# Reordering the end of attention and the first feed-forward block of an AdaLN layer

## The chip, the cores and the metric

The kernel runs on one core of one Trainium2 chip. The metric is the device time of one execution in microseconds, the median of several runs.

## The reference

The input x has 2 sequences of 4096 tokens with 512 features. Six modulation rows (shift, scale and gate, for the attention and for the feed-forward) come from a small product of silu(c) and wmod. Then, with fp32 throughout:

```
h = layernorm(x) * (1 + ca) + sa
prev = h shifted by one token;  lin(m, W) = (h + (prev - h) * m) @ W.T
r, a, g = sigmoid(lin(..));  k = tanh(lin(..));  v = lin(..)
decay = exp(-softplus(lin(x_w, W_w)));  u = a * k * v
state_t = state_{t-1} * decay_t + u_t;  mixed_t = r_t * state_t
mn = groupnorm(mixed, 16 heads of 32) * gn_w + gn_b
x = x + ga * (mn * g @ W_out.T + b_out)
h = layernorm(x) * (1 + cb) + sb
x = x + gb * (relu(h @ W1 + b1) @ W2 + b2)
```

## The kernel before, in words

**Tiling.** The 8192 tokens are 16 blocks of 512 (`TOK`). First all 16 blocks run through attention, whose output goes to DRAM (`o`), then all 16 through the feed-forward. In both halves block 0 is written out by hand, blocks 1 to 14 are a hardware loop (`Fori`), and block 15 is again by hand. Every fp32 product is split into high and low parts (`fp32r`) and takes three matmuls of 128x512 (`split_product`, L61). TensorE (PE) has 720 matmuls a block, 336 in attention and 384 in the feed-forward.

**Attention.** A block has six projection phases in the order w, k, a, v, r, g (`PROJ`); each takes four input pieces of 128 features, so pieces 0 to 23. A piece is scaled by ScalarE (ACT, `scale_prev`), mixed by VectorE (DVE, `mix_piece`), rounded to its high part by ACT (`hi_piece`) and reduced to its low part by DVE (`lo_piece`, L1013), and feeds 12 matmuls. Six PSUM banks are used in turn: `bank_free` (L525) lets PE write a bank again once its old content has been read, so the r phase needs the v products (`use_v`, L1030) and the g phase the r gates. Before the g phase PE does the output projection of the block before (`output`, L589), into two further banks that ACT copies out (`copy_output`). DVE multiplies a and v into u, scans it along the tokens (`scan`, L1036), multiplies by r (`use_r`), transposes 32x32 blocks (`turn`, L1055) and does the group norm (`group_sum`, `group_center`, `group_variance`, `group_scale`) with ACT's squares and POOL's power (`group_rstd`, L1403); the result is gated, split and projected during the next block.

**The norm of the next block** runs alongside: DVE takes the stats and the moments (`layer_norm_moments`, L986, six small instructions) and sets the modulation row (`set_current`, L974), POOL computes rstd (`layer_norm_rstd`, L1395), ACT normalises (`layer_norm`, L724), DVE transposes blocks of rows (`turn_rows`, L999), SyncE (SP) exchanges the rows by 16 transfers (`exchange_rows`, L405) and ACT modulates into hT (`modulated`, L704).

**The last attention block** (`last_body`, DVE L1286, ACT L868) prepares feed-forward block 0 instead: DVE adds a bias row to x (`bias_first`), joins x with the attention output of block 0 (`join_first`, L1276), takes the stats, and later splits the modulated hT into h_hi and h_lo (`split_h`, L1259). Weights W1 and W2 are loaded into the slots of used projection weights; ACT rounds them (`weight_hi`), DVE subtracts (`part_lo`).

**The feed-forward** has 16 iterations j of 128 hidden features. In each, PE does `up(j)` (12 matmuls) and `down(j - 2)` (12 matmuls, four token tiles of three); ACT applies relu, DVE rounds (`hidden_hi`, L1715), POOL subtracts (`hidden_lo`, L1770). In block 0 a function `alongside(j)` of each engine adds what is left of attention: the last block's group norm, gating and output projection (before `up` of j = `OUTPUT_AT`), and the weight splits. The next block's join, norm and transposes stand at fixed iterations of DVE (`JOIN_AT`, `LN_AT`, later by `LATER` in block 0). At the end of a block DVE adds the bias to the four sums (`sum_out`), scales them and adds x (`scale_sum`, L1726).

**Order.** Nothing is scheduled by a planner: each engine runs its own program in the order written, and semaphores hold it where it needs another. All transfers stand in SP's queue, in order.

Of the kernel before, what the change touches and what calls it, by code (L numbers as in the profile page):

```python
# [26 lines left out]
P = 128  # L27
D = 512
# [23 lines left out]
ACT_OUT = PIECES - KC  # L52

# [138 lines left out]
def attention(nc, ctx, x, o_out, gate_dram, mixes, w_proj, w_out, b_out, gn, cT_in, wmod, w1_view,  # L192
# [66 lines left out]
    g_eps = sb("g_eps", [P, RUNS])  # L259
    state = sb("state", [P, KC])  # L260
# [69 lines left out]
    gate_used = sem("gate_used")  # L330
    scanned = sem("scanned")
# [55 lines left out]
    def sync(sp):  # L387
# [86 lines left out]
        def load_w2(q):  # L474
            sp.dma_start(w_raw[:, KC + q], w2_view[:, q * KC:(q + 1) * KC, :])\
              .then_inc(w2_in[q], 16)
# [28 lines left out]
        load_w2(3)  # L505
# [11 lines left out]
        load_w2(2)  # L517
# [123 lines left out]
    def scalar(act):  # L641
# [26 lines left out]
        def out_of_psum(i, m, outputs):  # L668
# [3 lines left out]
            for o in outputs:  # L672
# [31 lines left out]
        def modulated(b, chunks):  # L704

            act.wait_ge(current_set, b + 1)
# [161 lines left out]
        def last_body(i):  # L868
# [39 lines left out]
            out_of_psum(i, 5, (0, 1))  # L908
            out_of_psum(i, 5, (2, 3))
# [4 lines left out]
        def alongside(j):  # L914

            if j < KC:
                group_affine(last, j)
            if j == 0:
                weight_hi(act, w1_in[2], w_raw[:, 2], w_hi[:, 2], f_hi_set)
            elif j == 2:  # L920
                weight_hi(act, w2_in[1], w_raw[:, KC + 1], w_hi[:, KC + 1], f_hi_set)
            elif j == 3:
                y_hi_chunk(last, 0)
            elif j == 4:
                y_hi_chunk(last, 1)
                y_hi_chunk(last, 2)
                y_hi_chunk(last, 3)
                weight_hi(act, w1_in[3], w_raw[:, 3], w_hi[:, 3], f_hi_set)
            elif j == 5:
                for s in range(SUB):  # L930
                    copy_output(last, s)
            elif j == 6:
                weight_hi(act, w2_in[3], w_raw[:, KC + 3], w_hi[:, KC + 3], f_hi_set)
            elif j == 8:
                weight_hi(act, w2_in[2], w_raw[:, KC + 2], w_hi[:, KC + 2], f_hi_set)
# [3 lines left out]
    def vector(dve):  # L939
# [34 lines left out]
        def set_current(b):  # L974

            if not (isinstance(b, int) and b == 0):
                dve.tensor_scalar(keep_now[:], keep[:, bass.ds(b, 1)], 1.0, None, ALU.mult)
            source = modulation[:, 1, 0] if isinstance(b, int) and b == blocks \
                else modulation[:, 0, b // per_batch]
            dve.tensor_scalar(current[:], source, 1.0, None, ALU.mult)\  # L980
               .then_inc(current_set, 1)
# [43 lines left out]
        def use_a(i, c):  # L1025
            dve.wait_ge(act_out, 5 * KC * i + 2 * KC + c + 1)
            dve.tensor_tensor(u[:, c, :], u[:, c, :], gates[:, c % GATE_RING], ALU.mult)\
               .then_inc(gate_used, 1)

        def use_v(i, c):  # L1030
            dve.wait_ge(proj_step, output_done(i, V_AT, c))
            dve.wait_ge(gate_used, 2 * KC * i + c + 1)
# [3 lines left out]
        def scan(i, c):  # L1036
# [3 lines left out]
            wait(dve, state_kept, KC * (i - 1) + c + 1)  # L1040
# [3 lines left out]
            dve.wait_ge(scanned, KC * i + c + 1)  # L1044
# [833 lines left out]
```

## Time and profile before

| | us |
|---|---|
| median of 3 runs | 2691.05 |
| lowest and highest run | 2689.17, 2691.8 |
| the profiled execution, its own time | 2687.76 |
| span of the profiled execution | 2685.7 |
| TensorE busy in that span | 2647.8 |

The times of instructions below count from the start of the span. In a timeline a row is: start, length, engine, line, operation, output and inputs with their shapes, how many were merged, and in brackets the idle time before it and what ended that. An instruction's length overlaps the next one's start, so distances between starts say more than lengths.

### The profile page before, as it was taken

What the parts mean: (1) busy time and instruction counts of PE and PEld (TensorE: products, weight loads), DVE (VectorE), ACT (ScalarE), POOL (GpSimd) and SP (SyncE); (2) the same over time, 40 slices, a digit from 0 to 9 for tenths busy, and PEclk for the clock granted to TensorE, in tenths of its full rate; (3) what the DMA queues carried; (4) which work ended last, traced back from release to release, by engine and by line L of the source; (5) the groups of instructions that cost most, each with busy time, mean ns of one, the idle gap of its engine ahead of it and who ended that gap; (6) DMA issues with size and microseconds to landing.
All of it is one profiled execution on the core that took longest, in us unless ns stands there. A gap on an engine that the chain in (4) does not pass through costs nothing.

```text
span 2685.7 us, 35293 instructions
## 1 busy us (share of the span) xinstructions
PE 2647.8 (99%) x11608; PEld 2170.1 (81%) x11608; DVE 1807.3 (67%) x2968; ACT 1119.4 (42%) x1829; POOL 688.5 (26%) x506
## 2 busy tenths in 40 slices
PE   8999999999999999998999999999999999999998
PEld 4788888888888888877778888888888888888887
DVE  7999999999999999988644454444545354445541
ACT  6677677776677777765311111111111111111111
POOL 0221122222221122222422222222222222223221
PEclk9999999999999999999999999999999999999999
DMA  6111111111111111134221221112120212122110
GB/s 238 31 48 47 36 35 38 45 34 46 47 47 47 27 38 44 38 95 126 75 63 16 62 58 52 39 39 62 47 62 16 62 51 59 17 61 61 48 31 16
DMA packets 321231, 141.33 MB, mean 53 GB/s; under 512 B 268592, under 2 KB 268720, under 8 KB 321200
## 3 DMA queue, kind: packets, MB, share of 16 engines
q1 hardware_dynamic: 321200, 140.93, 19.1%
q8 instruction: 18, 0.29, 0.1%
q14 instruction: 13, 0.11, 0.0%
HBM read 74.82 MB, written 33.57 MB: 40 GB/s over the span
## 4 chain that ended last, share of the span: by engine, by line
PE 92%; DVE 4%; DMA 1%; ACT 1%; SPq 1%; issue 1%; POOL 0%; ACTq 0%; DVEq 0%
PE ps L63 30%; PE ps L65 30%; PE ps L64 30%; DVE w_lo L1015 1%; PE ps L155 1%; DVE mixed_in L1010 0%; DMA f_gate_rows<-gate_cols 0%; SPq L413 0%; SPq L1553 0%; DVE w_lo L148 0%; ACT w_hi L658 0%; DMA wmod_y<-in_wmod 0%; ACT w_hi L142 0%; DVE square_normed L1091 0%; DVE g_sig L1097 0%
## 5 line engine op out<-in xcount | busy, mean ns | idle before, releaser
L1772 POOL TENSOR_TENSOR hid_lo<-hid,hid_hi 128x512 fp32r<-128x512 f32 x256 | 377.6, 1475 | 973.2 <-DVE hid_hi L1719 973.2
L63 PE MATMUL ps<-w_hi 128*128 128x512 f32 x1536 | 600.0, 391 | 17.3 <-DVE x2t L1033 5.9
L1638 ACT ACTIVATE hid<-ps,b 128x512 f32<-128x512 f32 x256 | 176.1, 688 | 1036.9 <-PE ps L65 1036.7
L64 PE MATMUL ps<-w_lo,w_hi 128*128 128x512 f32 x1536 | 598.4, 390 | 0.0
L65 PE MATMUL ps<-w_hi,w_lo 128*128 128x512 f32 x1536 | 598.2, 389 | 0.0
L1719 DVE CAST hid_hi<-hid 128x512 fp32r<-128x512 f32 x256 | 109.2, 427 | 724.4 <-PE ps L65 599.6
L63 PE MATMUL ps<-w_hi,hid_hi 128*128 128x512 f32 x1024 | 399.2, 390 | 2.9 <-POOL hid_lo L1772 2.9
L63 PE MATMUL ps<-h_hi,w_hi 128*128 128x512 f32 x1024 | 398.9, 390 | 2.5 <-DVE h_lo L1263 1.3
L64 PE MATMUL ps<-w_lo,hid_hi 128*128 128x512 f32 x1024 | 398.9, 390 | 0.0
L65 PE MATMUL ps<-w_hi,hid_lo 128*128 128x512 f32 x1024 | 398.8, 389 | 0.0
L64 PE MATMUL ps<-h_lo,w_hi 128*128 128x512 f32 x1024 | 398.4, 389 | 0.0
L65 PE MATMUL ps<-h_hi,w_lo 128*128 128x512 f32 x1024 | 398.4, 389 | 0.0
L658 ACT ACTIVATE w_hi<-mixed_in 128x512 fp32r<-128x512 f32 x384 | 242.2, 631 | 286.9 <-PE ps L65 267.0
L63 PEld LDWEIGHTS ps<-w_hi 128*128 128x128 f32 x1536 | 288.8, 188 | 84.6 <-issue 8.3
L65 PEld LDWEIGHTS ps<-w_hi,w_lo 128*128 128x128 f32 x1536 | 288.7, 188 | 60.2
L64 PEld LDWEIGHTS ps<-w_lo,w_hi 128*128 128x128 f32 x1536 | 288.8, 188 | 59.5
L1015 DVE TENSOR_TENSOR w_lo<-mixed_in,w_hi 128x512 fp32r<-128x512 f32 x384 | 264.3, 688 | 69.9 <-ACT w_hi L658 69.3
L1010 DVE SCALAR_TENSOR_TENSOR mixed_in<-hT,unmix,mixed_in 128x512 f32<-128x512 f32 x384 | 283.0, 737 | 0.8 <-ACT mixed_in L650 0.7
L650 ACT ACTIVATE mixed_in<-hT,mix 128x512 f32<-128x512 f32 x384 | 273.7, 713 | 0.1
L1406 POOL TENSOR_TENSOR g_var<-g_sum,share 128x16 f32<-128x16 f32 x64 | 34.1, 533 | 895.0 <-DVE g_sum L1081 895.0
L63 PEld LDWEIGHTS ps<-h_hi,w_hi 128*128 128x128 f32 x1024 | 192.2, 188 | 44.3 <-DVE h_lo L1263 2.1
L63 PEld LDWEIGHTS ps<-w_hi,hid_hi 128*128 128x128 f32 x1024 | 192.5, 188 | 43.1 <-POOL hid_lo L1772 3.3
(116 smaller groups left out, 3345.3 us busy)
## 6 DMA issues: line engine op xcount, KB each, us to landing
x2t<-in_x SPq DMA_DIRECT2D x31, 1024.0 KB, 5.2
o<-o_stage SPq DMA_DIRECT2D x64, 256.0 KB, 2.0
x2t<-turned SPq DMA_DIRECT2D x240, 64.0 KB, 2.3
xn<-o SPq DMA_DIRECT2D x15, 1024.0 KB, 6.3
xn<-hT SPq DMA_DIRECT2D x240, 64.0 KB, 2.2
out<-x2t SPq DMA_DIRECT2D x15, 1024.0 KB, 8.0
w_raw<-in_W SPq DMA_DIRECT2D x8, 1024.0 KB, 5.9
wmod_y<-in_wmod SPq DMA_DIRECT2D x4, 512.0 KB, 5.8
```

What stands on the lines that cost most here:

```text
L63: pe.matmul(acc, a_hi, b_hi, start=first, stop=False)
L64: pe.matmul(acc, a_hi, b_lo, start=False, stop=False)
L65: return pe.matmul(acc, a_lo, b_hi, start=False, stop=last)
L155: last = pe.matmul(rows, silu[:, k, :], wmod_group[:, k, :], start=k == 0, stop=k == KC - 1)
L650: act.activation(mixed_in[:, n % F32_RING], hT[:, c, 0:TOK], ACT.Copy, scale=mix[:, n:n + 1]).then_inc(prev_scaled, 1)
L658: act.activation(in_hi[:, n % HI_RING], mixed_in[:, n % F32_RING], ACT.Copy)\
L1010: dve.scalar_tensor_tensor(made, hT[:, c, 1:1 + TOK], unmix[:, n:n + 1], made, ALU.mult, ALU.add).then_inc(mix_ready, 1)
L1015: dve.tensor_tensor(in_lo[:, n % HI_RING], mixed_in[:, n % F32_RING], in_hi[:, n % HI_RING].bitcast(F32), ALU.subtract)\
L1406: pool.tensor_tensor(g_var[:, c, :], g_sum[:, c, :], share[:], ALU.mult)\
L1638: act.activation(hid[:, j % 2], up_bank[j % 2], ACT.Relu, bias=b1[:, j:j + 1])\
L1719: dve.tensor_copy(hid_hi[:, j % 2], hid[:, j % 2]).then_inc(hid_hi_set, 1)
L1772: pool.tensor_tensor(hid_lo[:, j % 2], hid[:, j % 2], hid_hi[:, j % 2].bitcast(F32), ALU.subtract).then_inc(hid_lo_set, 1)
```

## The change

In the last attention block the a and v products move between the pieces of the r phase, ahead of half of the stats, and the row transposes move behind the last piece and the first scan. ACT's normalisations move behind piece 22. The moments and `set_current` of every block but the first move to POOL, as nine and two small instructions. The state is kept by one DVE instruction a block instead of four; r is multiplied into the gate tile, so that u is free earlier. Centering, variance and the following steps of the last group norm move from the end of attention into iterations 0 to 7 of feed-forward block 0, the attention output to iteration 9, the join and norm of block 1 one iteration later (`DELAY` 3 in place of `LATER` 2), its modulation behind the last relu. W2's last two quarters swap their slots and loads. In the last feed-forward block the bias is added to x early (`fold_bias`), the last two down chunks are ordered by token tile (`down_last`), and a sum takes two instructions (`last_sum`) in place of three.

The core of the diff:

```diff
+OUTPUT_AT = 9
+W2_SLOT = [KC, KC + 1, KC + 3, KC + 2]
@@ SP, after the last attention block
         load_w2(1)
-        load_w2(3)
+        load_w2(2)
...
         sp.wait_ge(out_done, SUB * blocks)
-        load_w2(2)
+        load_w2(3)
@@ ACT, out_of_psum
-                    wait(act, blocks_turned, KC * (i - 1) + o + 1)
+                    wait(act, r_used, KC * (i - 1) + o + 1)
+                    wait(act, state_kept, i)
                     target = u[:, o, :]
...
-                    n = {"a": 0, "r": 1}[name] * KC + o
-                    wait(act, gate_used, 2 * KC * i + n + 1 - GATE_RING)
-                    target = gates[:, n % GATE_RING]
+                    if name == "a":
+                        wait(act, blocks_turned, KC * (i - 1) + o + 1)
+                    else:
+                        act.wait_ge(gate_used, KC * i + o + 1)
+                    target = gates[:, o]
@@ ACT, last_body
             for n in range(16, 20):
                 y_hi_chunk(j, n - 16)
                 pieces(i, n, n + 1)
-                layer_norm(i + 1, n - 16)
             act.wait_ge(first_step, 2 * SUB)
             weight_hi(act, w1_in[0], w_raw[:, 0], w_hi[:, 0], f_hi_set)
             pieces(i, 20, 23)
+            for s in range(SUB):
+                layer_norm(i + 1, s)
+            pieces(i, 23, 24)
             out_of_psum(i, 4, (0, 1))
-            pieces(i, 23, 24)
+            copy_output(j, 0)
             out_of_psum(i, 4, (2, 3))
-            copy_output(j, 0)
             weight_hi(act, w1_in[1], w_raw[:, 1], w_hi[:, 1], f_hi_set)
             copy_output(j, 1)
-            modulated(blocks, (0, 1))
+            modulated(blocks, range(KC))
             copy_output(j, 2)
-            modulated(blocks, (2, 3))
             copy_output(j, 3)
-            group_square(i, 0)
             weight_hi(act, w2_in[0], w_raw[:, KC], w_hi[:, KC], f_hi_set)
-            for c in range(1, KC):
-                group_square(i, c)
@@ DVE, scan, keep_state, use_r
-            dve.tensor_scalar(state[:, c:c + 1], u[:, c, TOK - 1:TOK],
+        def keep_state(i):
+            dve.wait_ge(scanned, KC * (i + 1))
+            dve.tensor_scalar(state[:].unsqueeze(2), u[:, :, TOK - 1:TOK],
                               keep[:, bass.ds(i + 1, 1)], None, ALU.mult)\
...
-        def layer_norm_moments(b):
-            dve.wait_ge(ln_stats, SUB * (b + 1))
-            moments_steps(dve, ln_step, MOMENT_STEPS * b, stats, less_mean[:],
-                          var_eps[:], scratch, -0.5)
@@ DVE, last_body, from piece 15
             piece(i, 15)
+            use_a(i, 0)
+            piece(i, 16)
             join_first(SUB - 1)
-            for s in range(SUB):
-                dve.wait_ge(first_step, 2 * s + 2)
-                layer_norm_stats(blocks, s)
-            layer_norm_moments(blocks)
-            set_current(blocks)
-            for c in range(KC):
-                if c == KC - 1:
+            use_a(i, 1)
+            piece(i, 17)
+            for q in range(SUB):
+                if q == 2:
+                    use_a(i, 2)
                     use_v(i, 0)
-                use_a(i, c)
-                if c == KC - 1:
+                    piece(i, 18)
+                    use_a(i, 3)
                     use_v(i, 1)
-                piece(i, 16 + c)
-                if c < KC - 1:
-                    y_lo_chunk(j, c)
+                    piece(i, 19)
+                dve.wait_ge(first_step, 2 * q + 2)
+                layer_norm_stats(blocks, q)
             use_v(i, 2)
             use_v(i, 3)
-            piece(i, 20)
-            turn_rows(blocks, 0)
-            turn_rows(blocks, 1)
-            piece(i, 21)
-            turn_rows(blocks, 2)
-            turn_rows(blocks, 3)
-            piece(i, 22)
-            y_lo_chunk(j, 3)
+            for c in range(KC - 1):
+                piece(i, 20 + c)
+                y_lo_chunk(j, c)
+            y_lo_chunk(j, KC - 1)
+            piece(i, 23)
             scan(i, 0)
-            piece(i, 23)
+            for q in range(SUB):
+                turn_rows(blocks, q)
             for c in range(1, KC):
                 scan(i, c)
             for c in range(KC):
                 use_r(i, c)
+            part_lo(1, 0, w1_ready[0])
             for c in range(KC):
                 turn(i, c, EXCHANGE * blocks)
-                if c > 0:
-                    group_sum(i, c - 1)
-            part_lo(1, 0, w1_ready[0])
...
+            for c in range(KC):
+                split_h(c)
+            for c in range(KC):
+                group_sum(i, c)
@@ POOL, new (nine instructions, then rstd, then two)
+        def moments(b):
+            pool.wait_ge(ln_stats, SUB * (b + 1))
+            pool.tensor_tensor(diff, mean_e, mean_o, ALU.subtract).then_inc(pool_step, 1)
+            pool.tensor_tensor(m2, m2_e, m2_o, ALU.add).then_inc(pool_step, 1)
+            pool.tensor_tensor(less_mean[:], mean_e, mean_o, ALU.add).then_inc(pool_step, 1)
...
+            pool.tensor_tensor(var_eps[:], m2, diff, ALU.add).then_inc(ln_step, 1)
+        def next_norm(b):
+            moments(b)
+            layer_norm_rstd(b)
+            set_current(b)
         def body(i):
             for c in range(KC):
                 group_rstd(i - 1, c)
-            layer_norm_rstd(i + 1)
+            next_norm(i + 1)
@@ feed-forward, PE, last block
+        def down_last(i):
+            a, b = JC - 2, JC - 1
+            for s, j in ((0, a), (1, a), (0, b), (1, b), (2, a), (2, b), (3, a), (3, b)):
@@ feed-forward, ACT, block 0
-                    if j == 13:
-                        modulated(1, 0)
-                    elif j == 14:
-                        modulated(1, 1)
-                        modulated(1, 2)
-                    elif j == 15:
-                        modulated(1, 3)
+                    if j == JC - 1:
+                        for c in range(KC):
+                            modulated(1, c)
@@ feed-forward, DVE, last block
+        def last_sum(i, s):
+            dve.wait_ge(down_step, F2_STEPS * i + JC - 1 + s)
+            dve.wait_ge(bias_folded, SUB)
+            dve.tensor_tensor(xn[:, s, :], sums[s], gate[:, i // per_batch, :], ALU.mult)\
+               .then_inc(last_scaled, 1)
+            dve.wait_ge(last_scaled, s + 1)
+            part = xt[:, i % 2, s, :]
+            dve.tensor_tensor(part, part, xn[:, s, :], ALU.add).then_inc(out_ready, 1)
```

## Rows read from the trace of the kernel before

**Rows 1.** The page, busy time of each engine in the span.

```profile
PE 2647.8 (99%) x11608; PEld 2170.1 (81%) x11608; DVE 1807.3 (67%) x2968; ACT 1119.4 (42%) x1829; POOL 688.5 (26%) x506
```

**Rows 2.** PE busy in windows (matmuls), then granted clock, DMA share, GB/s.

```profile
1160.00:1400.00 240.00, 225.13 (x968) 0.98 0.30 92
1400.00:1640.00 240.00, 240.00 (x1061) 1.00 0.17 44
...
1218.00:1236.00 18.00, 11.87 (x44) 0.81 0.17 59
...
1358.00:1370.00 12.00, 9.13 (x33) 0.86 0.10 15
```

**Rows 3.** Waits of PE from 1150 to 1420: us, times, longest.

```profile
PE ps L63 <- DVE x2t L1033: 5.9, 1, 5.9
PE ps L63 <- POOL hid_lo L1772: 2.9, 1, 2.9
PE ps L63 <- ACT x2t L688: 2.6, 1, 2.6
```

**Rows 4.** Timeline of DVE, last attention block (low piece 15, stats, v product).

```profile
1215.55 0.69 DVE L1015 TENSOR_TENSOR w_lo<-mixed_in,w_hi 128x512 fp32r<-128x512 f32 x1
...
1217.55 2.47 DVE L984 BATCH_NORM_STATS2 stats<-x2t 128x6 f32<-128x512 f32 x4
...
1229.70 0.68 DVE L1033 TENSOR_TENSOR x2t<-x2t,ps 128x512 f32<-128x512 f32 x1
```

**Rows 5.** POOL: two groups by shape (busy, mean ns), then its timeline.

```profile
L1406 POOL TENSOR_TENSOR g_var<-g_sum,share 128x16 f32<-128x16 f32 x64 | 34.1, 533 | 895.0 <-DVE g_sum L1081 895.0
...
L1400 POOL TENSOR_TENSOR negated<-less_mean,rstd 128x4 f32<-128x4 f32 x17 | 4.8, 283 | 1.3
...
1113.08 1.01 POOL L1397 TENSOR_TENSOR rstd<-var_eps,half 128x4 f32<-128x4 f32 x1
...
1220.92 1.52 POOL L1397 TENSOR_TENSOR rstd<-var_eps,half 128x4 f32<-128x4 f32 x1 [33.42 <-DVE var_eps L80]
1222.52 1.58 POOL L1400 TENSOR_TENSOR negated<-less_mean,rstd 128x4 f32<-128x4 f32 x1
```

**Rows 6.** Timeline of ACT, a loop block and the last attention block.

```profile
1125.60 0.82 ACT L728 ACTIVATE x2t<-x2t,negated,rstd 128x512 f32<-128x512 f32 x1
...
1138.14 0.63 ACT L658 ACTIVATE w_hi<-mixed_in 128x512 fp32r<-128x512 f32 x1 [0.95 <-PE ps L65]
...
1224.13 0.81 ACT L728 ACTIVATE first<-x2t,negated,rstd 128x512 f32<-128x512 f32 x1 [7.14 <-POOL negated L1400]
```

**Rows 7.** Timelines of SP's queue, DVE and ACT around the row exchanges.

```profile
1239.28 10.78 SPq L413 DMA_DIRECT2D first<-turned  x16
...
1251.82 1.30 DVE L1060 STREAM_TRANSPOSE turned<-x2t 128x512 f32<-128x512 f32 x2 [1.61 <-DMA first<-turned]
...
1259.38 0.42 DVE L1261 CAST h_hi<-hT 128x512 fp32r<-128x512 f32 x1
...
1347.87 11.16 SPq L1553 DMA_DIRECT2D xn<-hT  x16
...
1360.80 0.81 ACT L1631 ACTIVATE hT<-xn,f_current 128x512 f32<-128x512 f32 x1 [12.44 <-DMA xn<-hT]
```

**Rows 8.** Timelines of POOL and DVE at the end of the program.

```profile
2672.09 1.29 POOL L1772 TENSOR_TENSOR hid_lo<-hid,hid_hi 128x512 fp32r<-128x512 f32 x1 [4.15 <-DVE hid_hi L1719]
...
2674.92 0.69 DVE L1724 TENSOR_TENSOR xn<-ps,f_bias 128x512 f32<-128x512 f32 x1 [2.91 <-PE ps L65]
2675.65 0.69 DVE L1729 TENSOR_TENSOR xn<-xn,f_gate 128x512 f32<-128x512 f32 x1
...
2676.98 0.68 DVE L1724 TENSOR_TENSOR xn<-ps,f_bias 128x512 f32<-128x512 f32 x1
```

**Rows 9.** First loop block: DVE's small instructions (window), then PE's timeline.

```profile
122.88:123.95 1.07, 0.94 (x9) 1.00 0.06 15
...
132.75 0.50 PE L63 MATMUL ps<-w_hi 128*128 128x512 f32 x1 [2.21 <-ACT x2t L688]
```

More of the change, by code:

```diff
@@ L259, in attention @@
     g_eps = sb("g_eps", [P, RUNS])
+    part_d = sb("part_d", [P, SUB])
+    ln_eps = sb("ln_eps", [P, SUB])
+    ones = sb("ones", [P, 2, KC])
     state = sb("state", [P, KC])
@@ L972, in feed_forward_gate, with set_first_current @@
             gate_columns(dve, gate_cols[:, 2], gate_cols[:, 3], later_columns[3], gate_step, GATE_STEPS)
[L974 to L980, printed above, removed]
+        def set_first_current():
+            dve.tensor_scalar(current[:], modulation[:, 0, 0], 1.0, None, ALU.mult)\
                .then_inc(current_set, 1)
@@ L1039, in scan @@
             dve.wait_ge(v_out, KC * i + c + 1)
-            wait(dve, state_kept, KC * (i - 1) + c + 1)
+            wait(dve, state_kept, i)
             dve.tensor_tensor_scan(u[:, c, :], decay[:, c, :], u[:, c, :],
@@ L1372, in alongside @@
-            if j == 2:
-                gate_y(last, 0)
-            elif j == 3:
-                gate_y(last, 1)
+            if 3 <= j < 3 + KC:
+                group_scale(last, j - 3)
+                turn_back(last, j - 3)
+            if j == 3:
                 part_lo(5, KC + 1, w2_ready[1])
             elif j == 4:
+                gate_y(last, 0)
+            elif j == 5:
+                gate_y(last, 1)
+                part_lo(4, 2, w1_ready[2])
+            elif j == 6:
                 gate_y(last, 2)
+                y_lo_chunk(last, 0)
+            elif j == 7:
@@ L1401, in layer_norm_rstd, with set_current @@
                 .then_inc(ln_rstd, 1)
+        def set_current(b):
+            keep_b = keep[:, bass.ds(b, 1)]
+            source = modulation[:, 1, 0] if isinstance(b, int) and b == blocks \
+                else modulation[:, 0, b // per_batch]
+            pool.wait_ge(h_ready, KC * b)
+            pool.tensor_tensor(keep_now[:], keep_b, ones[:, 0, 0:1], ALU.mult).then_inc(current_set, 1)
+            pool.tensor_tensor(current[:], source, ones[:], ALU.mult).then_inc(current_set, 1)
+        def next_norm(b):
+            moments(b)
+            layer_norm_rstd(b)
+            set_current(b)
         def group_rstd(j, c):
@@ L1433, in gpsimd @@
             group_rstd(last - 1, c)
-        layer_norm_rstd(blocks)
-        group_rstd(last, 0)
-        group_rstd(last, 1)
+        next_norm(blocks)
         def alongside(j):
-            if j < 2:
-                group_rstd(last, j + 2)
+            if 1 <= j <= KC:
+                group_rstd(last, j - 1)
         return alongside
@@ L1602, in down @@
                 last = split_product(pe, sums[s], hid_hi[:, j % 2, rows],
-                                     hid_lo[:, j % 2, rows], w_hi[:, KC + j // KC, j % KC, :],
-                                     w_lo[:, KC + j // KC, j % KC, :],
+                                     hid_lo[:, j % 2, rows], w_hi[:, W2_SLOT[j // KC], j % KC, :],
+                                     w_lo[:, W2_SLOT[j // KC], j % KC, :],
                                      j == 0, j == JC - 1)
                 if j == JC - 1 or s == SUB - 1:
+                    last.then_inc(down_step, 1)
+        def down_last(i):
+            a, b = JC - 2, JC - 1
+            for s, j in ((0, a), (1, a), (0, b), (1, b), (2, a), (2, b), (3, a), (3, b)):
+                rows = slice(s * P, (s + 1) * P)
+                if s == 0:
+                    pe.wait_ge(hid_lo_set, JC * i + j + 1)
+                last = split_product(pe, sums[s], hid_hi[:, j % 2, rows],
+                                     hid_lo[:, j % 2, rows], w_hi[:, W2_SLOT[j // KC], j % KC, :],
+                                     w_lo[:, W2_SLOT[j // KC], j % KC, :], False, j == b)
+                if j == b:
                     last.then_inc(down_step, 1)
@@ L1615, in body @@
                     down(i, j - 2)
-            down(i, JC - 2)
-            down(i, JC - 1)
+            if after:
+                down(i, JC - 2)
+                down(i, JC - 1)
+            else:
+                down_last(i)
         body(0, True)
@@ L1737, in body @@
                 hidden_hi(i, j)
+                if not after and JOIN_AT <= j < JOIN_AT + SUB:
+                    fold_bias(i, j - JOIN_AT)
                 if before and j < SUB:
                     scale_sum(i - 1, j)
-                later = 0 if before else LATER
+                later = 0 if before else DELAY
                 if not before:
@@ L1755, in body @@
             for s in range(SUB):
-                sum_out(i, s)
-                if not after:
-                    scale_sum(i, s)
+                if after:
+                    sum_out(i, s)
+                else:
+                    last_sum(i, s)
         body(0, False, True)
@@ L1780, in body @@
                     alongside(j)
-                if after and j == LN_AT + (LATER if first else 0):
+                if after and j == LN_AT + (DELAY if first else 0):
                     layer_norm_rstd(i + 1)
```

135 lines of the change are left out of this document (80 added, 55 removed).

## The prediction

> **What bounds the kernel now.** I read the page's busy line first: TensorE (PE) is busy 2647.8 us of a span of 2685.7 us [rows 1]. So only a stretch in which PE waits can give time back. The windows show where that is. Undisturbed, PE starts 1061 matmuls in 240 us, 0.2262 us each; from 1160 to 1400 us, where attention ends and the feed-forward begins, it starts 968 [rows 2]. The 93 missing ones are 21.0 us. That stretch and the two ends of the program are all that this change can reach; in the loops PE has no gap.
>
> The waits of PE in that stretch name the gaps [rows 3], and short windows size them (their edges count too, so these are a little low). In 18 us 79.6 matmuls fit and 44 start: 8.1 us are lost at 1218 to 1236, 5.9 in a wait, the rest at a granted clock of 0.81. In 12 us 53.1 fit and 33 start: 4.5 us at 1358 to 1370, 2.9 in a wait, the clock again below full (0.86) [rows 2]. The wait of 2.6 us near 1199 costs about 2.8. The remaining 21.0 - 8.1 - 4.5 - 2.8 = 5.6 us are small waits at the start of the feed-forward.
>
> The large gap has its cause on other engines. VectorE (DVE) finishes the last join, takes four stats in a row and the moments, and only then the gates and v products; the product that frees PE's bank starts at 1229.70 [rows 4]. ScalarE (ACT) meanwhile stands 7.14 us before the first normalisation, waiting for POOL, with the next input pieces queued behind it [rows 6].
>
> **The change, part by part.** A DVE instruction of 512 columns takes 2.47 / 4 = 0.62 us in a row [rows 4]. A piece is 12 matmuls, 2.71 us.
>
> *Phase r of the last attention block.* Bias and joins 0 to 2 stay where they are, with DVE's wait for their rows; the 2.8 us near 1199 stay with them. The new order counts from 1215.55 + 0.6 = 1216.15. The first v product is the 12th instruction from there: 1216.15 + 12 x 0.62 = 1223.6. PE wants it when two quarters of the first r piece are done; it stopped in the old run at 1230.4 - 5.9 = 1224.5 and is, without the short wait before, there at 1223.9. No loss. The second v product is the 16th, 1226.1, and PE wants it at 1224.6: 1.5 us, 1.7 with the restart. The normalisations no longer stand before pieces 17 to 22 on ACT. Gain 8.1 - 1.7 = **6.4**.
>
> *Moments on POOL.* The fourth stats are the 20th instruction, done at 1228.6. Then POOL issues nine instructions of 128x4 in place of six on DVE. None of these forms is in the trace on POOL. Below: the subtraction-free neighbour `negated` has a mean of 0.283 [rows 5], 0.36 with the 0.08 us that separate two dependent ones (1220.92 + 1.52 to 1222.52). Above: the same instruction took 1.58 once, beside a full DVE, 1.66 with the gap. I take 0.61, from the 0.533 mean of the 128x16 product [rows 5], which likewise runs in a mix of quiet and full DVE. Nine give 5.5 us (3.2 to 14.9), rstd 1.6 and `negated` 0.9 (0.36 to 1.66) come behind: ready at 1236.6 (1233.8 to 1246.8).
>
> Queued behind ACT's wait are four normalisations, piece 23, two r gates and the first output copy: eight instructions of 0.65 (rows of 0.82 and 0.63 [rows 6], which overlap by 0.1), so the copy ends at 1241.8. PE ends the first r piece at 1226.9, reaches the attention output at 1226.9 + 3 x 2.71 = 1235.0 and needs that bank two token tiles (24 matmuls, 5.4 us) later, at 1240.5: 1.3 us, and 0.5 more at the next copy, before which the second W1 split stands. Loss **1.8** (0 to 12).
>
> *Start of the feed-forward.* DVE now takes piece 23 and one scan before the row transposes: the piece ends at 1240.9, the scan, some 1.3, at 1242.3, the four transposes at 1244.8. SP's sixteen exchange transfers take as long as before, from 1239.28 to DVE's release at 1251.82, 12.5 us [rows 7]: 1257.3. What is late next is DVE: `turn` waits for the rows, and four turns (2.5) and four splits (a cast of 0.42, 0.45 with its gap [rows 7], and 0.62) stand behind. The last low part is there at 1264.1, the first up ends at 1264.8; PE, done with attention at 1258.5, would have ended it at 1261.2. Loss 3.6, and I keep 0.4 for small waits. Against the old 5.6 that is a gain of **1.6**. SP's later transfers (W2, the copies out, x) follow by the same 5 us; their users stand an iteration later.
>
> *Group norm inside the feed-forward, W2 order, output at j = 9.* Eight instructions of DVE, four of ACT and twelve of POOL come after attention's end, spread over iterations of 24 matmuls, 5.43 us. They cost nothing as long as hid_lo, which follows them on POOL, stays under two iterations late; if that cover goes, each us of it is PE's. Swapping W2's last two quarters moves the same bytes. The gates in place of u, one state operation for four: in the loops PE waits for none of them.
>
> *End of feed-forward block 0.* The wait of 2.9 us came from ACT: it stood 12.44 us for the exchange, in front of relu 14 [rows 7]. Now all four modulations follow relu 15, so only the next block's first up can wait. It is wanted at 1264.8 + 2.7 + 14 x 5.43 + 10.9 + 0.4 + 5.4 = 1360.3. DVE's transposes run in iteration 13, end at 1346.7, plus 12.9 of exchange (1347.87 to 1360.80 [rows 7]), 0.8 of modulation, splits until 1364.7: the first up ends at 1365.4 in place of 1363.0. Loss 2.4 in place of 4.5, gain **2.1**.
>
> *First loop block.* Without moments DVE is 1.07 us earlier from 122.88 on, and the wait of 2.21 us that ends at 132.75 hangs on that chain [rows 9]. Gain **1.1** (0 to 1.1, since POOL's result could be late here too).
>
> *Tail.* The old end is four sums of three instructions, 2676.98 - 2674.92 = 2.06 us each, after the first token tile [rows 8]. With the bias folded in earlier the step of 0.73 goes: 1.33 each. PE began the last chunk 0.9 us before that sum, at 2674.0, and the chunk before at 2671.3; after two tiles of it (1.4 us) the new order needs hid_lo 15 at 2672.7, and that ends at 2673.4 [rows 8]. PE waits 0.7, the first tile is there 0.6 earlier than before, at 2674.3, and four times 1.33 end at 2679.7 in place of 2683.2. Gain **3.4** (3.0 if hid_lo takes 0.4 longer, 4.2 if it holds nobody up). Five fold instructions run where DVE waits for casts.
>
> Sum: 6.4 - 1.8 + 1.6 + 2.1 + 1.1 + 3.4 = 12.8 us. The profiled execution took 2687.76 us and would take 2675.0. It lies 3.3 us below the median of the runs shown, 2691.05; I forecast the median, 2691.05 - 12.8 = 2678.3. A difference under 0.2%, 5.4 us, cannot be told from no change here.
>
> **The rivals.** *One: POOL's moments take the high price.* All nine run in a stretch where DVE issues two-input instructions without a pause. For: `negated` at 1222.52 took 1.58, over five times its mean [rows 5]. Against: the mean itself, and 0.533 for four times the columns. At 1.66 each the normalisation is 10.2 us later, and output copies, row exchange and first up follow one for one: gain 12.8 - 10.2 = 2.6, 2688.5 us, no change. The Trainium skill, SBUF — State Buffer, "Who interferes with whom", has a VectorE instruction with two SBUF inputs and a GpSimd instruction that reads SBUF exclude one another for a whole instruction. By that, each POOL instruction waits out one of DVE's: the 1.58 agrees, the means do not.
>
> *Two: the transition only shifts its waits.* The words say that the join moves into phase v, but in the diff joins 0 to 2 and the rows' wait stay. If what phase r gives is lost again at the exchange, where DVE, SP and ACT stand in one chain, only tail and first block remain: 4.5 us, 2686.5, no change. Against it: the chain starts from a PE that is 7 us earlier.
>
> *Three: slower, in the loop.* There the moments stand behind four group chains on POOL, which is free at 1113.08; ACT's normalisation starts at 1125.60 [rows 5, 6]. PE ends piece 13 at 1138.14 [rows 6], so needs piece 12 at 1132.7, and that follows the normalisation by 2.1: it may start by 1130.6. The 17.5 us less 1.4 for rstd and `negated` leave 1.79 for each of nine, 1.70 without the gap. Above that price each 0.1 us costs 0.9 us in each of 14 blocks. At 1.9 it is 1.8 x 14 = 25 us, and with rival one's loss about 2714 us. For: the single 1.58. Against: everything else on POOL.
>
> **How the numbers follow.** Forecast 0.76, rival one 0.10, rival two 0.08, rival three 0.06. Within the forecast, the low POOL price gives back 1.8 us at the output and some 1 us at the first up, and the tail 0.8: 16.4 us; with the spread of the runs (2.6 us) the range begins at 2672.5. Above, it takes in rival two and most of rival one: 2687.5. Faster by over 0.2% is the forecast and the faster edges of rivals one and two, 0.80; within 0.2% 0.14; slower 0.06.
>
> **What would show it.** Right: no PE wait on the first v product; a wait of one to two us on the second; waits at the output for ACT's copies no longer than POOL's nine instructions are late; a wait for h_lo at the first up of blocks 0 and 1; about 37 fewer matmuls missing (8.3 us) in the 240 us of the transition; a last DVE sum 3 us after PE's end. Wrong: POOL instructions of 128x4 over 1.2 us in phase r, any PE wait in the loops, or a new wait for hid_lo or w2 in iterations 2 to 8.

## The result and the profile after

The changed kernel takes 2683.68 us (median of 7 runs, 2680.84 to 2684.15), the kernel before 2691.07 us beside it (7 runs, 2688.60 to 2692.78). The ratio is 0.9972, 95% interval 0.9960 to 0.9983: faster by 7.4 us. Forecast were 2678.3 us and 12.8 us of gain. The profiled execution took 2683.98 us, span 2681.5, only 3.8 us under that of before (2687.76).

The page's busy line and the windows after answer to [rows 1, 2]. A row of the windows has the stretch, its length, the busy time and count of PE, PEld (weight load), DVE, ACT and POOL, then granted clock, DMA share and GB/s.

```profile
PE 2651.5 (99%) x11608; PEld 2172.7 (81%) x11608; DVE 1781.2 (66%) x2792; ACT 1119.5 (42%) x1829; POOL 741.9 (28%) x685
```

```profile
1160.00:1400.00 240.00, 227.50 (x967) 183.40 (x966) 164.88 (x240) 100.40 (x150) 82.28 (x60) 0.98 0.31 92
...
1196.00:1212.00 16.00, 12.55 (x43) 9.78 (x42) 13.24 (x22) 10.03 (x18) 0.00 (x0) 0.79 0.21 67
1218.00:1236.00 18.00, 18.00 (x81) 14.90 (x80) 17.90 (x30) 10.81 (x16) 6.20 (x9) 1.00 0.22 80
```

PE starts 967 matmuls in the transition where it started 968: in these two executions the transition as a whole gave nothing. Yet phase r is full, 81 matmuls in the 18 us that held 44. The 16 us before it are not: 43 where 72 fit, and where before had 59. The waits of PE in the transition say the same, beside [rows 3]:

```profile
PE ps L65 <- ACT x2t L698: 3.4, 1, 3.4
PE ps L65 <- DVE w_lo L150: 1.9, 1, 1.9
PE ps L65 <- DVE h_lo L1768: 1.9, 1, 1.9
PE ps L65 <- ACT o_stage L759: 1.8, 2, 1.5
PE ps L65 <- DVE h_lo L1271: 1.7, 1, 1.7
PE ps L65 <- ACT hid L1698: 1.0, 1, 1.0
```

The wait of 5.9 for the v product is gone; the one near 1199 is longer (3.4 for 2.6), and w_lo and o_stage are new among the long ones. The wait for relu 0 (`hid`) is not new: it was 0.9 in before. Three timelines of the changed kernel show where they come from. First the one near 1199: SP stores the third gate row, waits for that, and only then loads the rows for which DVE waits 5.34 us (SP's two, then DVE; the v products of [rows 4] last).

```profile
1170.08 1.10 SPq L436 DMA_DIRECT2D f_gate_rows<-gate_cols  x2
1182.58 0.33 SPq L490 DMA_DIRECT2D rows_sb<-o_gate_rows  x1
...
1187.52 1.29 DVE L1281 TENSOR_TENSOR x2t<-x2t,rows_sb 128x512 f32<-128x512 f32 x2 [5.34 <-DMA rows_sb<-o_bias_rows]
...
1223.89 0.68 DVE L1042 TENSOR_TENSOR x2t<-x2t,ps 128x512 f32<-128x512 f32 x1
...
1226.36 0.68 DVE L1042 TENSOR_TENSOR x2t<-x2t,ps 128x512 f32<-128x512 f32 x1
```

The v products end at 1224.57 and 1227.04 (start and length), about 1 us after the forecast's 1223.6 and 1226.1, which count finished instructions; in [rows 4] the first ended at 1230.38. The low part of piece 15, from which the forecast counts, itself started 0.8 later (1216.37 for 1215.55). Then the moments: six POOL instructions of 0.20 in a row, then three of about 2, and ACT's first normalisation behind `negated`, 1.7 us later than forecast, 0.9 of it because the statistics end later (1229.49 for 1228.6) (POOL, DVE beside it, ACT).

```profile
1229.64 0.20 POOL L1407 TENSOR_TENSOR scratch<-stats 128x4 f32<-128x4 f32 x1 [43.02 <-DVE stats L994]
...
1230.70 1.91 POOL L1416 TENSOR_TENSOR scratch<-scratch 128x4 f32<-128x4 f32 x1
1232.56 1.91 POOL L1417 TENSOR_TENSOR scratch<-scratch,ln_eps 128x4 f32<-128x4 f32 x1
1234.56 2.39 POOL L1419 TENSOR_TENSOR var_eps<-scratch 128x4 f32<-128x4 f32 x1
...
1229.42 1.26 DVE L1042 TENSOR_TENSOR x2t<-x2t,ps 128x512 f32<-128x512 f32 x2
1230.60 0.74 DVE L1019 SCALAR_TENSOR_TENSOR mixed_in<-hT,unmix,mixed_in 128x512 f32<-128x512 f32 x1
...
1238.35 2.94 ACT L738 ACTIVATE first<-x2t,negated,rstd 128x512 f32<-128x512 f32 x4 [4.01 <-POOL negated L1426]
```

Last the start of the feed-forward part: ACT waits 3.01 for the copy-out's store, and its W2 split stands ahead of relu 0; DVE makes two centerings ahead of W2's low part, for which PE waits (ACT, DVE, PE). In before ACT waited longer for that store, 4.46 (last row).

```profile
1264.50 1.22 ACT L759 ACTIVATE o_stage<-ps 128x512 f32<-128x512 f32 x2 [3.01 <-DMA o<-o_stage]
1265.61 1.91 ACT L144 ACTIVATE w_hi<-w_raw 128x2048 fp32r<-128x2048 f32 x1
...
1269.32 0.72 ACT L1698 ACTIVATE hid<-ps,b 128x512 f32<-128x512 f32 x1
...
1270.41 2.40 DVE L1087 SCALAR_TENSOR_TENSOR turned<-g_sum,turned 128x512 f32<-128x512 f32 x2
1272.73 2.28 DVE L150 TENSOR_TENSOR w_lo<-w_raw,w_hi 128x2048 fp32r<-128x2048 f32 x1
...
1275.06 0.50 PE L65 MATMUL ps<-w_hi,hid_hi 128*128 128x512 f32 x1 [1.94 <-DVE w_lo L150]
```

```profile
1257.80 0.60 ACT L749 ACTIVATE o_stage<-ps 128x512 f32<-128x512 f32 x1 [4.46 <-DMA o<-o_stage]
```

The two ends came as forecast: the first loop block's wait is 1.04 shorter than in [rows 9], and the last sums, two instructions each, begin 2.85 behind the last cast of `hid_hi`, where they began 3.33 behind it, and follow at 1.33 instead of 2.06. From that cast to the end of the span are 10.7 us instead of 14.1 (the last row is the cast in before).

```profile
131.83 0.50 PE L65 MATMUL ps<-w_hi 128*128 128x512 f32 x1 [1.17 <-ACT x2t L698]
...
2670.76 0.43 DVE L1775 CAST hid_hi<-hid 128x512 fp32r<-128x512 f32 x1 [5.01 <-PE ps L67]
2673.61 0.69 DVE L1804 TENSOR_TENSOR xn<-ps,f_gate 128x512 f32<-128x512 f32 x1 [2.42 <-PE ps L67]
...
2678.32 0.69 DVE L1808 TENSOR_TENSOR x2t<-x2t,xn 128x512 f32<-128x512 f32 x1
```

```profile
2671.59 0.43 DVE L1719 CAST hid_hi<-hid 128x512 fp32r<-128x512 f32 x1 [5.01 <-PE ps L65]
```

### The profile page after: what moved, and what is told of

Its sections match the earlier page's. It is cut to its first block, busy times and chain, and to the rows that moved or that the text cites. A ratio compares the mean times of both kernels' runs of the same rounds, so it can differ in the third digit from the quotient of the medians.

```text
span 2681.5 us, 35216 instructions
## 1 busy us (share of the span) xinstructions
PE 2651.5 (99%) x11608; PEld 2172.7 (81%) x11608; DVE 1781.2 (66%) x2792; ACT 1119.5 (42%) x1829; POOL 741.9 (28%) x685
## 4 chain that ended last, share of the span: by engine, by line
PE 93%; DVE 3%; DMA 1%; issue 1%; SPq 1%; ACT 1%; POOL 0%; POOLq 0%; ACTq 0%; DVEq 0%
PE ps L65 31%; PE ps L66 31%; PE ps L67 31%; PE ps L157 1%; DVE w_lo L1024 1%; DVE mixed_in L1019 0%; DMA f_gate_rows<-gate_cols 0%; SPq L1598 0%; SPq L420 0%; PE ps L547 0%; DMA o<-o_stage 0%; DVE w_lo L150 0%; ACT w_hi L665 0%; DVE turned L1087 0%; DVE stats L994 0%
```

## The experiments

Theory: phase r's gain is real, and is given back near 1199, at the output, and at two waits behind the feed-forward's start, for relu 0 and for W2's low part. Rivals: POOL's price takes it; or the transition only shifts its waits and tail and first block are all there is.

For each profile I summed PE's losses by place: the distance between the starts of successive matmuls, as far as it is over 0.227 us, from 1195, 1215, 1234, 1253 and 1345 to 1375 us. A fall of the granted clock counts where it happens. Ratios go against the kernel before, timed beside each; its medians were 2689.55 to 2691.07. The runs were spread over three chips, so medians of two runs can differ by chip as well.

| kernel | median us | ratio, 95% | near 1199 | phase r | output | start of FF | next FF block | sum |
|---|---|---|---|---|---|---|---|---|
| before | 2691.07 | | 2.9 | 8.1 | 0.3 | 4.7 | 4.7 | 20.8 |
| before_again | 2689.87 | 0.9998 (0.9988 to 1.0008) | 5.2 | 6.3 | 0.2 | 4.9 | 4.5 | 21.0 |
| before_rows_first | 2685.43 | 0.9987 (0.9977 to 0.9996) | 0 | 8.0 | 0 | 4.9 | 4.5 | 17.3 |
| after | 2683.68 | 0.9972 (0.9960 to 0.9983) | 6.6 | 0 | 2.3 | 8.5 | 3.3 | 20.8 |
| after_again | 2682.01 | 0.9973 (0.9962 to 0.9983) | 5.6 | 0.2 | 2.4 | 7.1 | 3.1 | 18.5 |
| old_tail | 2685.77 | 0.9984 (0.9975 to 0.9993) | 5.8 | 0.2 | 2.4 | 8.8 | 3.1 | 20.3 |
| rows_first | 2678.26 | 0.9958 (0.9944 to 0.9971) | 0 | 1.5 | 2.4 | 7.3 | 4.3 | 15.5 |
| w2_first | 2681.56 | 0.9969 (0.9957 to 0.9981) | 5.9 | 0.2 | 2.4 | 6.7 | 3.2 | 18.3 |
| weights_first | 2676.66 | 0.9956 (0.9942 to 0.9970) | 1.7 | 1.9 | 2.4 | 3.7 | 2.9 | 12.6 |
| moments_on_vector | 2677.86 | 0.9961 (0.9946 to 0.9975) | 1.8 | 1.9 | 0 | 5.5 | 3.1 | 12.3 |
| all_but_moments | 2675.64 | 0.9944 (0.9931 to 0.9958) | 0 | 1.5 | 2.4 | 4.3 | 3.0 | 11.3 |
| all_together | 2670.91 | 0.9933 (0.9919 to 0.9947) | 0 | 1.5 | 0 | 3.0 | 3.1 | 7.7 |
| vector_order_undone | 2676.52 | 0.9949 (0.9934 to 0.9964) | 0 | 6.6 | 0 | 2.8 | 3.9 | 13.3 |
| next_join_earlier | 2667.76 | 0.9914 (0.9901 to 0.9928) | 0 | 1.5 | 0 | 3.2 | 0.2 | 4.9 |

**Both kernels again, unedited.**

> The changed kernel once more, unedited, for a second profile and as the yardstick of the runs beside it. Theory (the transition's gain in phase r is given back at the wait near 1199 with the fall of the granted clock, and at two new waits behind the start of the feed-forward part): the same places lose again, 20 to 22 us from 1160 to 1400, of them 6 to 7 near 1199, ratio to the kernel before 0.9965 to 0.9980. Rival (the loss near 1199 is chance, a store that landed late in that one profile): under 4 us near 1199, and the span of the profiled execution 3 us shorter.

> The kernel before once more, unedited, for a second profile. Theory (near 1199 both kernels wait for the rows behind the slow store, by an amount that changes from run to run with where the store lands): 1.5 to 7 us lost near 1199, phase r again 8 us, and 19 to 25 us in all from 1160 to 1400. Rival (the change made the loss near 1199): 2.9 us there again, and 20.8 us in all.

Near 1199 after_again loses 5.6 (6 to 7 expected, and 18.5 for 20 to 22 in all), and before_again 5.2 where the first profile lost 2.9: before_again's row of PE's windows has 50 of 72 matmuls there, and its granted clock falls as in the changed kernel.

```profile
1196.00:1212.00 16.00, 12.72 (x50) 10.02 (x49) 14.07 (x23) 11.28 (x20) 0.00 (x0) 0.89 0.20 67
1218.00:1236.00 18.00, 13.18 (x52) 10.36 (x51) 16.57 (x35) 10.83 (x16) 3.11 (x2) 0.91 0.20 65
```

So that loss is in both kernels and varies with the execution, and what is lost there is not lost again in phase r, where PE then comes later: 11.0 and 11.5 for the two together before, 6.6 and 5.8 after.

**rows_first and before_rows_first.**

```
-        store_gate(2, 2)
-        sp.wait_ge(gates_out, 3 * 16 * batches)
+        sp.wait_ge(gates_out, 2 * 16 * batches)
         (loads of the two rows into rows_sb)
+        store_gate(2, 2)
...
+        sp.wait_ge(gates_out, 3 * 16 * batches)
         (load of f_gate)
```

> The loads of the two broadcast rows are issued ahead of the store of the third gate row. Theory: VectorE's wait of 5.3 us for the rows at 1182 goes, with it TensorE's wait of 3.45 us near 1199 and the granted clock at half behind it, together 6.7 us; about 1.7 us of it may come back in phase r, where TensorE is then earlier; so 5 to 6.7 us less than the changed kernel. Rival (the transition only shifts its waits): the 6.7 us come up again in phase r or at the output projection, and the time is within 1.5 us of the changed kernel's. Second rival (the output's wait is POOL's, measured from TensorE's arrival): the output's wait alone grows from 2.3 us to 2.3 + 6.7 us, as the normalisation's chain does not move; no gain.

> The kernel before with the one edit of rows_first (the broadcast rows loaded ahead of the store of the third gate row). Theory (the loss near 1199 belongs to both kernels and was hidden from the prediction's sum by one profile in which the clock stayed up): this kernel gains 2.7 to 6 us on the kernel before, its phase r still loses about 8 us, and against rows_first it is 7.5 to 10 us slower, of which the tail and the first loop block are 4.5. Rival (the change itself made the loss near 1199 larger): no gain over 2.7 us here. Rival two of the prediction (the transition only shifts its waits): against rows_first it is 4.5 us slower and no more.

The loss near 1199 is zero in both, so the store in front of the loads was its cause. before_rows_first takes 4.1 us less than the kernel before beside it (2.7 to 6 expected). rows_first gained 3.75 us on after_again by the medians, less than the 5 to 6.7 expected: 1.3 came back in phase r (as expected), 1.2 at the next block's start, where the clock fell to 0.91 of full in its profile. Its two windows, and the same two of before_rows_first:

```profile
1196.00:1212.00 16.00, 16.00 (x72) 13.24 (x71) 14.30 (x23) 12.95 (x23) 0.00 (x0) 1.00 0.38 132
1218.00:1236.00 18.00, 16.74 (x74) 13.34 (x72) 13.38 (x22) 9.38 (x13) 8.65 (x13) 1.00 0.18 60
```

```profile
1196.00:1212.00 16.00, 16.00 (x72) 13.27 (x71) 14.29 (x24) 12.19 (x23) 0.00 (x0) 1.00 0.33 112
1218.00:1236.00 18.00, 12.11 (x46) 9.20 (x45) 16.68 (x27) 12.58 (x19) 2.32 (x2) 0.81 0.17 59
```

This pair is the undisturbed comparison: phase r loses 8.0 before and 1.5 after. But the transition as a whole loses 17.3 and 15.5: the output and the start of the feed-forward lose 2.4 more each. Between the two kernels, timed on two chips, are 7.2 us of the medians and 5.8 of the profiled executions (2684.03 and 2678.26); the theory's 7.5 was missed. Rival two's 4.5 is not excluded by the time: the two intervals of the ratio leave 0.0006 to 0.0052 between the kernels, 1.6 to 14 us.

**w2_first and weights_first.**

```
 ScalarE, last block:     - weight_hi(w2_in[0])   behind the copies of the output
 ScalarE, chunk 0:        + weight_hi(w2_in[0])   behind relu 0
 VectorE, chunk 0:        part_lo(3, KC) ahead of group_center 0 and 1 instead of behind them
 weights_first besides:   part_lo(2, 1) behind part_lo(1, 0), ahead of the turn, instead of chunk 2
```

> At the first feed-forward chunk ScalarE's copy of the first part of W2 goes behind the first relu, and VectorE makes its low part ahead of the first two centerings. Theory: TensorE's wait of 1.04 us for relu 0 goes, that of 1.94 us for the low part shrinks to about 0.5 us, and the granted clock does not fall behind it (2 us); 3 to 5 us less than the changed kernel. Rival (the transition only shifts its waits): the centerings, the group norm behind them and the last output come later by 2.3 us and stop TensorE in the middle of the block or at its end, and the time is within 1 us of the changed kernel's.

> As w2_first, and VectorE makes the low part of the second part of W1 too ahead of the turn, in the 4.4 us in which it waits there for the exchange. Theory: w2_first fell because the low part that it left behind the group norm (1.94 us of wait at 1280, at the fifth up product) took the place of the one that it moved; with both moved the waits at 1268, 1273 and 1280 go but for about 0.8 us, and 2.5 to 4 us are gained on the changed kernel. Rival (the transition only shifts its waits): a third wait comes up behind it, at the ninth up product or the second down product, and the time is within 1 us of the changed kernel.

w2_first gained 0.45 us: the theory missed. The wait for relu 0 went, that for W2's low part fell to 0.75, but PE then waited 1.94 us for W1's second low part, which stood behind the group norm's centerings and variances on DVE (the end of that queue in its timeline):

```profile
1278.46 1.27 DVE L1092 TENSOR_REDUCE g_sum<-square_normed 128x16 f32<-128x512 f32 x2
1279.65 2.28 DVE L150 TENSOR_TENSOR w_lo<-w_raw,w_hi 128x2048 fp32r<-128x2048 f32 x1
```

The rival's number was right and its mechanism half so: a wait did move, from one low part to the next, but not to the output. With both moved, weights_first's start loses 3.7 instead of 7.1 and no third wait came up. It takes 5.35 us less than after_again, but 3.9 of that is a smaller loss near 1199 in its profile (1.7 for 5.6), of which 1.7 came back in phase r; 3.4 are the edit's.

**The moments.**

```
-            next_norm(blocks)            (POOL: moments, rstd and negated, current)
+            layer_norm_rstd(blocks)
+            set_current(blocks)
             layer_norm_stats(blocks, 3)  (VectorE)
+            moments_steps(dve, ...)
```

> The moments of the last block alone back on VectorE, six short operations behind the four statistics; everything else as changed. Theory: the chain from the last statistics to the normalisation shrinks from 8.7 us to about 4 us (the moments 1 to 1.5, POOL's power 1.5 and its product 1.6), the output's wait of 2.3 us goes; the exchange starts up to 4 us earlier, so the start of the feed-forward part loses 1 us less at least; 2.3 to 5 us less than the changed kernel. Rival (the waits only shift): the output's wait goes and the same time is waited for at the feed-forward part's start; within 1 us of the changed kernel. Second rival (VectorE's own queue decides in phase r): the moments ahead of the last two v products give phase r a loss of 1 to 2 us; no gain.

> The edits of rows_first, weights_first and moments_on_vector together on the changed kernel. Theory (the places are separate losses): the gains add, 8 to 12 us less than the changed kernel, 2670 to 2674 us. Rival (they feed each other): TensorE, earlier by 3 to 4 us from 1199, meets phase r's v products and the exchange earlier, and half of it comes back as waits there: 2674 to 2677 us.

> all_together with the moments of the last block on POOL again, as the change has them: the price of that one step where nothing else stands in front of it. Theory (POOL's nine instructions are on the path from the last statistics to the output): the output's wait of 2.4 us is back and the start of the feed-forward part loses 0.5 to 2 us more than in all_together, 2.7 to 4.5 us more than all_together's 2670.9 us, with phase r at the same 1.5. Rival (the later normalisation was hidden by the exchange): under 1.5 us more.

In moments_on_vector's timeline the six VectorE instructions take 0.7 us, and from the first of them to the end of `negated` are 2.7 us instead of 8.7 (DVE's first and last, then POOL's two):

```profile
1226.90 0.17 DVE L75 TENSOR_TENSOR scratch<-stats 128x4 f32<-128x4 f32 x1
...
1227.53 0.16 DVE L82 SCALAR_TENSOR_TENSOR var_eps<-scratch 128x4 f32<-128x4 f32 x1
...
1227.78 1.01 POOL L1432 TENSOR_TENSOR rstd<-var_eps,half 128x4 f32<-128x4 f32 x1 [41.04 <-DVE var_eps L82]
1228.86 0.76 POOL L1435 TENSOR_TENSOR negated<-less_mean,rstd 128x4 f32<-128x4 f32 x1
```

The output's loss is gone, and phase r loses 1.9 as it does in weights_first beside it: for phase r the moments need not leave VectorE. The loss near 1199 was small here too (1.8), so the price is read from all_but_moments less all_together: 4.7 us by the medians, 2.8 by the profiled executions (2673.97 and 2671.19), 3.6 by the losses, for 2.7 to 4.5 expected. The gains add: all_together is 11.1 us under after_again, timed on another chip, and the three edits alone are 3.75, 3.4 and 2.8 to 4.7.

**vector_order_undone.**

```
+            join_first(3); four statistics; moments
+            for c in range(4): use_a(c), piece 16 + c, y_lo_chunk(c) for c < 3,
+                               use_v(0) and use_v(1) around the last use_a
-            (the products with a and v ahead of the last two statistics, y_lo_chunk behind)
```

> all_together with VectorE's order of before in phases v and r of the last block: the last join, all four statistics and the moments first, then the products with a and v with three low chunks of y between them. Theory (phase r's gain is VectorE's order alone: the v products come ahead of the last two statistics, the moments and the low chunks): phase r loses about 8 us instead of 1.5, with the granted clock near 0.8; the output and the exchange come earlier against phase r, so 4 to 6.5 us more than all_together. Rival (the gain needs the move of the group norm or of ScalarE's copies): phase r loses less than 4 us, and the time is within 2 us of all_together's.

5.6 us more than all_together, phase r 6.6 instead of 1.5, PE's one long wait again for the v product:

```profile
PE ps L65 <- DVE x2t L1050: 4.5, 1, 4.5
```

VectorE's order alone carries 5.1 of the 6.5 us; the loss came out under the 8 expected. What carries the other 1.4 was not tested: ScalarE's later normalisations stayed in this run. Nor were the state's one instruction, r in the gate tile and W2's order tried alone.

**old_tail.**

```
-                down_last(i)                       last two chunks by token tile
-                    fold_bias(i, j - JOIN_AT)      bias ahead of the last matmul
+                sum_out(i, s); scale_sum(i, s)     three steps for each tile
```

> The changed kernel with the tail of before (the last two chunks one after the other, bias added behind the last matmul, nothing folded ahead). Theory: 3.4 us more than the changed kernel, by the end of the trace alone. Rival two of the prediction with the transition at nothing would say the same, with the whole of the gain then being this and the first block's 1.1 us; rival (the tail's reordering is hidden by the store at the end): under 1 us.

3.76 us more than after_again, by the medians; the traces, from the last cast to the end, give the 3.4 expected (10.7 and 14.1 us).

**next_join_earlier.**

```
+    chunk 8: join(1, 0), join(1, 1);  chunk 9: join(1, 2)
-    chunks 8, 9, 10: join(1, 0), join(1, 1), join(1, 2)
     statistics, normalisation, turn: chunks 10, 11, 12 instead of 11, 12, 13
```

> all_together with the next feed-forward block's join drawn together: its first two steps at chunk 8, in the 9.8 us in which VectorE waits for TensorE's output, the third at chunk 9, the statistics, the normalisation and the turn each one chunk earlier. Theory (the loss at the second block's start, 3.1 us in all runs, is the chain join, statistics, normalisation, turn, exchange, which ends 1.9 us late): the loss goes, 2.5 to 3.1 us less than all_together, 2667.5 to 2668.5 us. Rival (the longer join delays the hidden chunks of VectorE): a wait for the high or low part of a hidden chunk appears at chunk 9 or 10, and the gain is under 1 us.

3.15 us less than all_together, and no wait of PE is left at the second block. What is left in the transition:

```profile
PE ps L65 <- DVE x2t L1050: 1.3, 1, 1.3
PE ps L65 <- DVE w_lo L150: 0.7, 1, 0.7
PE ps L65 <- DVE h_lo L1279: 0.5, 1, 0.5
```

At 2667.76 us this version is faster than both kernels, by 0.86% than the one before.

## Why the prediction was right or wrong

The time lies in the range, 5.4 us above the forecast, and partly by luck. Tail and first block gave what was forecast. Of the 8.3 us forecast for the transition, the first pair of profiles shows nothing (20.8 and 20.8), the second 2.5 (21.0 and 18.5), the undisturbed pair 1.8. The rest of the 7.4 us is what most executions of before lose over its profiled ones, which no step of the prediction contains. Two of its three signs of being wrong came: POOL instructions of 128x4 over 1.2 us in phase r (1.91 to 2.39), and a new wait for W2, 1.94 us ahead of the first down product, which is in iteration 2. Of its signs of being right, the 37 matmuls did not come. By its steps:

- *Phase r, 6.4:* right in size, as the undisturbed pair shows (8.0 to 1.5), and in mechanism: PE does not wait for the first v product and waits 1.3 us for the second in rows_first. In the changed kernel itself it lost nothing, since PE came late.
- *"The 2.8 us near 1199 stay":* mis-sized, 6.6 and 5.6, of which phase r gave back the 1.7 forecast there. One profile had passed for the rule. [Rows 2] had the clock at 0.81 after the long wait in phase r; that the wait near 1199 could end in the same way was not considered.
- *Moments on POOL, -1.8:* measured -2.3 and -2.4 at the output, and 2.8 to 4.7 in all. The chain came near by luck: the nine took 7.4 us for 5.5, `rstd` and `negated` 1.3 for 2.5, and no price of 0.61 each was seen. The six cheap ones ran beside VectorE's v products, which read one operand from PSUM, the dear ones beside series of instructions with SBUF operands alone. That is rival one's mechanism, for three of nine. On it the Trainium skill, SBUF — State Buffer, "Who interferes with whom", has GpSimd shut out for a VectorE instruction at a time; the trace agrees as to which instructions do it, but a wait here lasted three of them (1230.60 to 1232.55). The 1.58 of before, which the prediction took for one VectorE instruction, is longer than two of its 0.62 as well. In a loop block the last of the nine took 0.54 and ended with one VectorE instruction, so why three here stays open.
- *Start of the feed-forward, +1.6:* this step failed, by 3.1 to 4.5 us. The first up lost 3.1 to 3.3 for 3.6 forecast, but "I keep 0.4 for small waits" became 3.8 to 5.4 us: relu 0 behind ACT's copies and W2 split (it had cost 1.1 before and still did), W2's low part behind two centerings, and in the first profile alone a fall of the clock (some 1.5). The group norm's move was costed at nothing with POOL's hid_lo as the cover; I had not asked what else stands behind those instructions on VectorE, which was the weights' low parts. That a later SP queue harms nobody is not refuted: ACT waited 3.01 us for the store queued behind the exchange, but 4.46 before, and in w2_first it still waited 3.09 while PE's wait for relu 0 was gone.
- *Next block, +2.1:* 1.2 to 1.6, from 4.5 to 4.7 down to 3.1 to 3.3; the wait there changed from hid_lo to h_lo as forecast.
- *First block, 1.1, and tail, 3.4:* right; 1.0, and 3.4 by the traces (3.76 by the medians of old_tail).
- *The base:* both profiles of before lie 2 to 3 us under its medians (2687.76 and 2687.94); those of the changed kernel do not. So the medians differ by 7.4 to 8.6 us where the first pair of profiles differs by 3.8 and the second by 6.3. The mean granted clock of the profiled executions was 0.997; of the 57 executions of before at 0.994 or more that were timed beside the experiments, the 9 at 0.997 took 2687.9 us on average, the 30 at 0.996 2690.2 and the 18 below that 2691.4. So what the others lose more comes with a lower clock. Behind which wait it falls was not found: profiles show one execution each. The store near 1199 cannot be all of it, as before_rows_first spreads as far without it in front (2683.73 at 0.997, 2687.85 at 0.995).
- *The range:* its lower end should be 2672.05 by its own terms (2691.05 - 16.4 - 2.6), not 2672.5.

Rival three found no support: after has no PE wait in the loops. Rival two came near in size: most of phase r's gain was lost again in the transition. Its mechanism, one chain at the exchange, did not hold, since the new losses went when single instructions were moved with the exchange as it was (3.4 us in weights_first, 2.8 to 4.7 for the moments). Waits that move were seen within VectorE's queue (w2_first) and between 1199 and phase r.

## What to carry to other kernels

When work is moved past a stage, list for each engine's queue what now stands behind it and when its user needs that, weights as well as activations: here a loss of 3.4 us sat behind ScalarE's split of a weight and VectorE's group norm, and went by moving three instructions. Two stages in a row with slack between them share one lateness: size them together, and from more than one profile. Price a busy engine's small serial steps by what will run beside them in that place: in phase r they took 0.7 us on VectorE and 7.4 on POOL, while in a loop block the same nine took 2.1 on POOL and PE did not wait.

## What the hardware showed

A small POOL instruction (128x4) took 0.20 us beside VectorE products with a PSUM operand and 1.91 to 2.39 us beside series with SBUF operands only, with the same lengths in all_but_moments. The last of the nine took 2.39 us there, and 0.54 in a loop block beside one VectorE instruction with which it ended (POOL, DVE):

```profile
1113.64 0.54 POOL L1419 TENSOR_TENSOR var_eps<-scratch 128x4 f32<-128x4 f32 x1
...
1113.43 0.69 DVE L1024 TENSOR_TENSOR w_lo<-mixed_in,w_hi 128x512 fp32r<-128x512 f32 x1 [1.35 <-ACT w_hi L665]
```

The granted clock fell to half (1.2 GHz, a matmul every 0.43 us) after PE's wait of 3.45 us near 1199, not after the one of 2.65 us in before; after a wait of 2.02 us it fell in rows_first and after one of 1.95 us in after_again it stayed (first rows of PE's timeline after each wait, below). After the wait for W2's low part it fell in the changed kernel (1.94 us at 1275.06; granted clock 0.66 from 1275 to 1280) and stayed in after_again (1.95 us). So the length of the wait alone did not settle it.

```profile
1256.98 0.47 PE L65 MATMUL ps<-h_hi,w_hi 128*128 128x512 f32 x1 [2.02 <-DVE h_lo L1272]
...
1257.95 0.80 PE L65 MATMUL ps<-h_hi,w_hi 128*128 128x512 f32 x1
1258.54 0.63 PE L66 MATMUL ps<-h_lo,w_hi 128*128 128x512 f32 x1
```

```profile
1261.77 0.47 PE L65 MATMUL ps<-h_hi,w_hi 128*128 128x512 f32 x1 [1.95 <-DVE h_lo L1271]
...
1262.75 0.50 PE L65 MATMUL ps<-h_hi,w_hi 128*128 128x512 f32 x1
1263.08 0.40 PE L66 MATMUL ps<-h_lo,w_hi 128*128 128x512 f32 x1
```

The small gate store held SP for 12.50 us here (1170.08 to 1182.58), for 12.91 in after_again and, on another chip than that, for 10.84 in moments_on_vector; the loss near 1199 was 6.6, 5.6 and 1.8 us.
